# The first layers of two experts in the two halves of TensorE's rows, and a shift added behind the gates in four parts

## The chip, the cores and the metric

The kernel runs on one core of one Trainium2 chip. The metric is the device time of one execution in microseconds (us); a lower time is better. Times of the profile are those of one profiled execution, counted from the start of its span.

## What is computed

Two layers in post-norm form work on 2048 tokens of 128 features, `x = layernorm(x + f(x))` four times: a sparse attention, a mixture of eight experts with one expert per token, a gated linear recurrence (the scan), and a second mixture. The change lies in the second mixture, which the reference states so (cut to the core):

```python
spikes_enc = sigmoid(x @ enc_W + enc_b)                   # 128 -> 256
cont = spikes_enc @ s2c_W + s2c_b                         # 256 -> 64
logits = tanh(cont @ rW1 + rb1) @ rW2 + rb2               # 8 experts
probs = softmax(logits); topw, topi = top_k(probs, 2)
w = topw / topw.sum(-1)
gates = (one_hot(topi, 8) * w[..., None]).sum(1)
h = relu(einsum('nm,emh->enh', cont, We1) + be1)          # 64 -> 128, each expert
expert_out = einsum('enh,ehm->enm', h, We2) + be2         # 128 -> 64, each expert
out = einsum('enm,ne->nm', expert_out, gates)
spikes = sigmoid(out @ c2s_W + c2s_b)                     # 64 -> 256
y = layernorm(sigmoid(spikes @ dec_W + dec_b)) * ln_g + ln_b
```

The result of the layer is `layernorm(x + y)`. The first layer of an expert, the line with `We1`, sums over 64 features only.

## The kernel before

Each of the five engines has its own instruction list, written out by hand, and they meet through semaphores. The second mixture takes the 2048 tokens in four parts of 512, p = 0 to 3, with features along the partitions. On TensorE (`pe_mixture`) it has two loops. The first runs the stages `encode`, `compress`, `router`, `logits` and `logits_turned`, each one part behind the one before. `compress` writes the 64 features of `cont` twice, into partitions 0 to 63 and again into 64 to 127 of the tile `CT`. The second loop runs

```python
for t in range(7):
    for lag, stage in ((0, hidden), (1, expert), (2, spikes), (3, decode)):
        if 0 <= t - lag < 4:
            stage(t - lag)
```

so that TensorE's order is hidden(0), the turning of the gates, hidden(1), expert(0), hidden(2), expert(1), spikes(0), hidden(3), expert(2), spikes(1), decode(0), expert(3) and so on.

- `hidden(p)` (L1905) makes eight products, one per expert, of 512 columns each, into eight PSUM banks. One fp32 product is two passes of TensorE, so L1905 shows 16 MATMUL rows per part. The weights `We1` are a tile of 128 x 8 x 128: the real weights lie in partitions 0 to 63, zeros in 64 to 127, so that a product over all 128 rows gives the sum over 64. GpSimd writes the zeros (L2107) and TensorE waits for them once (`m_we1`).
- The bias and relu are done by ScalarE alone for p = 0 and by ScalarE (odd experts, L1978) and VectorE (even experts, L2067) in turn for the later parts.
- `expert(p)` (L1913) makes the second layers, two experts at a time in the two halves of the array's columns, into four banks. VectorE multiplies each bank with the gates `GB` (L2079) and adds up (L2085) to `OT`.
- `spikes(p)` (L1921) and `decode(p)` (L1930) follow, with ScalarE's sigmoids and VectorE's bias (L2089). Behind decode(3) come two layer norms on VectorE, ScalarE and GpSimd (`dve_twice`, `act_twice`, `pool_twice`).

The banks go round: of the eight, hidden(1) takes numbers 1 to 7 and 0, expert(0) 1 to 4, hidden(2) 5, 6, 7, 0 for experts 0 to 3 and 1 to 4 for experts 4 to 7, expert(1) 5, 6, 7, 0. A bank is taken again when its last reader has finished, so hidden(2) with experts 4 to 7 waits for VectorE's four gate products of part 0, and expert(1) for the relus of hidden(2).

Between the two loops VectorE computes the gates (`gates`, L2038 to L2059), a chain of small operations in which each waits for the one before; it ends with the tile `hg`, whose semaphore is `m_hg`. ScalarE's exponential (L1997) lies in the middle of that chain and ahead of the relus of hidden(0). TensorE turns `hg` (L1946), ScalarE copies it out (`gtT`), and SyncE's queue writes it to memory (`gt_d`) and reads it back eight times, each time spread over 64 partitions (L1846): two transfers of 512 KB for each part of `GB`.

GpSimd does three things in `pool_mixture`: it writes the zeros of `We1`; it adds the last norm's shift `ln_b` (tile `bet2`) to the layer's input `X0` for all tokens in one operation (L2110, output `XB`, 128 x 2048), as soon as the last part of the logits is out (`m_lg` at 4); and it runs its share of the final norms, which need `XB`.

The weights of the mixture are loaded by SyncE's queue during the first mixture, ahead of those of the scan (`sp_mixture_weights`, then `sp_scan`).

Of the kernel before, what the change touches and what calls it, by code (L numbers as in the profile page):

```python
# [10 lines left out]
ALU = mybir.AluOpType  # L11
# [4 lines left out]
NT = B * L // 128  # L16
# [1767 lines left out]
def mixture_weights(nc, ctx, m):  # L1784
    def sb(name, shape, dt=F32):
        return ctx.enter_context(nc.sbuf_tensor(name, shape, dt))

    m.Wen, m.ben, m.Wsc, m.bsc = sb("Wen", [128, 256]), sb("ben", [128, 2]), sb("Wsc", [128, 2, 2, 64]), sb("bsc", [128, 1])
    m.Wr1, m.br1, m.Wr2, m.br2 = sb("Wr1", [64, 64]), sb("br1", [64, 1]), sb("Wr2", [64, 8]), sb("br2", [8, 1])
    m.We1, m.be1, m.We2, m.be2 = sb("We1", [128, 8, 128]), sb("be1", [128, 8]), sb("We2", [128, 8, 64]), sb("be2", [128, 4])  # L1790
    m.Wcs, m.bcs, m.Wde, m.bde = sb("Wcs", [128, 256]), sb("bcs", [128, 2]), sb("Wde", [128, 2, 128]), sb("bde", [128, 128])
    m.gam2, m.bet2 = sb("lng", [128, 128]), sb("lnb", [128, 128])

MIX_LOADS = 2 + 2 * 3 + 13


def sp_mixture_weights(sp, s, m, a):
    def col(x):  # L1800
        return x.rearrange("(p o) -> p o", o=1)

    g = s["g_m"]
    sp.dma_start(m.Wen[:, :], a["enc_W"]).then_inc(g, 16)
    sp.dma_start(m.ben[:, :], a["enc_b"]).then_inc(g, 16)
    for k in range(2):
        sp.dma_start(m.Wsc[:, :, k, :], a["s2c_W"].rearrange("(k p) m -> p k m", p=128)).then_inc(g, 16)
        sp.dma_start(m.bsc[64 * k:64 * k + 64, :], col(a["s2c_b"])).then_inc(g, 16)
        sp.dma_start(m.Wcs[64 * k:64 * k + 64, :], a["c2s_W"]).then_inc(g, 16)
    sp.dma_start(m.We1[0:64, :, :], a["We1"].rearrange("e m h -> m e h")).then_inc(g, 16)  # L1810
    sp.dma_start(m.Wr1[:, :], a["rW1"]).then_inc(g, 16)
    sp.dma_start(m.br1[:, :], col(a["rb1"])).then_inc(g, 16)
    sp.dma_start(m.Wr2[:, :], a["rW2"]).then_inc(g, 16)
    sp.dma_start(m.br2[:, :], col(a["rb2"])).then_inc(g, 16)
    sp.dma_start(m.be1[:, :], a["be1"]).then_inc(g, 16)
    sp.dma_start(m.We2[:, :, :], a["We2"].rearrange("e h m -> h e m")).then_inc(g, 16)
    sp.dma_start(m.be2[:, :], a["be2"]).then_inc(g, 16)
    sp.dma_start(m.bcs[:, :], a["c2s_b"]).then_inc(g, 16)
    sp.dma_start(m.Wde[:, :, :], a["dec_W"].rearrange("(k p) d -> p k d", p=128)).then_inc(g, 16)
    sp.dma_start(m.bde[:, :], a["dec_b"].partition_broadcast(128)).then_inc(g, 16)  # L1820
    sp.dma_start(m.gam2[:, :], a["ln_g"].partition_broadcast(128)).then_inc(g, 16)
    sp.dma_start(m.bet2[:, :], a["ln_b"].partition_broadcast(128)).then_inc(g, 16)
# [32 lines left out]
def pe_mixture(pe, s, m, bank, freed):  # L1855
    def take(what, p, i=0):
        n = MIX_BANK[what, p, i]
        if n in freed:
            pe.wait_ge(*freed[n])
        return n, bank[n]  # L1860

    def encode(p):
        n, bk = take("xt", p)
        turned_tiles(pe, s, m, bk, p, 12 + p)
        freed[n] = s["xt"], 8 + p + 1
        if p == 0:
            pe.wait_ge(s["g_m"], 16 * MIX_LOADS)
        pe.wait_ge(s["xt"], 8 + p + 1)
        for k in range(2):
            n, bk = take("en", p, k)  # L1870
            pe.matmul(bk[:, :], m.Wen[:, 128 * k:128 * k + 128], m.XT[:, 512 * p:512 * p + 512], start=True, stop=True).then_inc(s["m_enm"], 1)  # L1871
            freed[n] = s["m_en"], 2 * p + k + 1

    def compress(p):
        n, bk = take("sc", p)
        pe.wait_ge(s["m_en"], 2 * p + 2)
        for k in range(2):
            t = pe.matmul(bk[:, :], m.Wsc[:, k, :, :].rearrange("p a m -> p (a m)"), m.EN[:, p % 2, k, :], start=(k == 0), stop=(k == 1))
        t.then_inc(s["m_scm"], 1)
        freed[n] = s["m_ct"], p + 1  # L1880

    def router(p):
        n, bk = take("r1", p)
        pe.wait_ge(s["m_ct"], p + 1)
        pe.matmul(bk[0:64, :], m.Wr1[:, :], m.CT[0:64, 512 * p:512 * p + 512], start=True, stop=True).then_inc(s["m_r1m"], 1)
        freed[n] = s["m_t1"], p + 1

    def logits(p):
        n, bk = take("r2", p)
        pe.wait_ge(s["m_t1"], p + 1)  # L1890
        pe.matmul(bk[0:8, :], m.Wr2[:, :], m.T1[:, p % 2, :], start=True, stop=True).then_inc(s["m_r2m"], 1)
        freed[n] = s["m_lt"], p + 1

    def logits_turned(p):
        n, bk = take("lt", p)
        pe.wait_ge(s["m_lt"], p + 1)
        for i in range(4):
            t = pe.transpose(bk[:, 8 * i:8 * i + 8], m.LT[:, p % 2, 128 * i:128 * i + 128], m.ident[0:8, 0:8])
        t.then_inc(s["m_ltm"], 1)
        freed[n] = s["m_lg"], p + 1  # L1900

    def hidden(p):
        for k in range(E1):
            n, bk = take("he", p, k)
            pe.matmul(bk[:, :], m.We1[:, k, :], m.CT[:, 512 * p:512 * p + 512], start=True, stop=True).then_inc(s["m_hem"], 1)  # L1905
            freed[n] = relu_done(s, p, k)

    def expert(p):
        for k in range(4):
            n, bk = take("ex", p, k)  # L1910
            for f in range(2):
                pe.wait_ge(*relu_done(s, p, 2 * k + f))
                t = pe.matmul(bk[64 * f:64 * f + 64, :], m.We2[:, 2 * k + f, :], m.HE[:, p % 2, 2 * k + f, :], start=True, stop=True)  # L1913
            t.then_inc(s["m_exm"], 1)
            freed[n] = s["m_pr"], 4 * p + k + 1

    def spikes(p):
        pe.wait_ge(s["m_ot"], p + 1)
        for k in range(2):
            n, bk = take("cs", p, k)  # L1920
            pe.matmul(bk[:, :], m.Wcs[:, 128 * k:128 * k + 128], m.OT[:, p % 2, :], start=True, stop=True).then_inc(s["m_csm"], 1)  # L1921
            freed[n] = s["m_sm"], 2 * p + k + 1

    def decode(p):
        n, bk = take("de", p)
        pe.wait_ge(s["m_sm"], 2 * p + 2)
        for i in range(4):
            o = slice(128 * i, 128 * i + 128)
            for k in range(2):
                t = pe.matmul(bk[:, o], m.SMx[:, p % 2, k, o], m.Wde[:, k, :], start=(k == 0), stop=(k == 1))  # L1930
        t.then_inc(s["m_dem"], 1)
        freed[n] = s["m_yb"], p + 1

    for t in range(8):
        for lag, stage in ((0, encode), (1, compress), (2, router), (3, logits), (4, logits_turned)):
            if 0 <= t - lag < 4:
                stage(t - lag)
    pe.wait_ge(s["m_we1"], 1)
    for t in range(7):
        for lag, stage in ((0, hidden), (1, expert), (2, spikes), (3, decode)):  # L1940
            if 0 <= t - lag < 4:
                stage(t - lag)
        if t == 0:
            n, bk = take("gt", 0)
            pe.wait_ge(s["m_hg"], 1)
            pe.transpose(bk[:, 0:128], m.hg[:, :, :, :].rearrange("p f k i -> p (f k i)"), m.ident).then_inc(s["m_gtm"], 1)  # L1946
            freed[n] = s["m_gtt"], 1


def relu_done(s, p, k):  # L1950

    if p == 0:
        return s["m_hea"], k + 1
    return (s["m_hea"], 8 + 4 * (p - 1) + k // 2 + 1) if k % 2 else (s["m_hev"], 4 * (p - 1) + k // 2 + 1)
# [148 lines left out]

def pool_mixture(g, s, m):
    g.wait_ge(s["g_m"], 16 * MIX_LOADS)
    g.wait_ge(s["ln_gg"], 6)
    g.memset(m.We1[64:128, :, :], 0.0).then_inc(s["m_we1"], 1)  # L2107
    g.wait_ge(s["m_we1"], 1)
    g.wait_ge(s["m_lg"], 4)
    g.tensor_tensor(m.XB[:, :, :], m.X0[:, :, :], m.bet2[:, :].unsqueeze(1).to_broadcast([128, NT, 128]), ALU.add).then_inc(s["n_xb"], 1)  # L2110
    g.wait_ge(s["n_xb"], 2)
    pool_twice(g, s, m, 16, m.gam2, m.XB)

# [8 lines left out]
m_en m_t1 m_gx m_hea m_sm m_y m_gtt""".split()  # L2122
DVE_SEMS = """prep_dve dve angle rt logit oh gs mx os y st ln_st ln_sh ln_nv
e_place e_xt e_ht w_v w_dve n_wg n_xp n_ga n_uv n_ev n_yv m_ct m_lt m_lg m_ge m_hg m_hev m_pr m_ot m_yb""".split()
POOL_SEMS = """pool blank zero src kt rotg e_one w_pool n_set n_xb ln_gg m_we1""".split()


def program(nc, x, a, f0, a1, f1, const, out):
    with ExitStack() as ctx:
        def sb(name, shape, dt=F32):  # L2130
            return ctx.enter_context(nc.sbuf_tensor(name, shape, dt))

        s = {n: ctx.enter_context(nc.semaphore(f"s_{n}")) for n in DMA_SEMS + PE_SEMS + ACT_SEMS + DVE_SEMS + POOL_SEMS}
        bank = [ctx.enter_context(nc.psum_tensor(f"bank{i}", [128, 512], F32)) for i in range(8)]
# [119 lines left out]
```

## Time and profile before

| what | value |
|---|---|
| time, median of 3 runs | 832.88 us (832.78 to 835.7) |
| time of the profiled execution | 835.57 us |
| its span, first to last instruction | 833.8 us |
| mean granted TensorE clock | 0.834 |
| TensorE busy (matmul) | 643.8 us, 77% |
| VectorE busy | 477.6 us, 57% |
| ScalarE busy | 351.2 us, 42% |
| GpSimd busy | 151.3 us, 18% |

The profiled execution takes 2.69 us more than the median; it is close to the slowest of the three runs. The page gives the busy time of each engine, the span in 40 slices, the chain of work that ended last, the costliest groups of instructions, and the DMA issues. PE is TensorE's matmul, PEld its weight loads, DVE is VectorE, ACT ScalarE, POOL GpSimd, SP SyncE. A granted clock of 1.0 is 2.4 GHz and of 0.5 is 1.2 GHz. The second mixture's stages lie in the last 120 us of the span.

### The profile page before, as it was taken

What the parts mean: (1) busy time and instruction counts of PE and PEld (TensorE: products, weight loads), DVE (VectorE), ACT (ScalarE), POOL (GpSimd) and SP (SyncE); (2) the same over time, 40 slices, a digit from 0 to 9 for tenths busy, and PEclk for the clock granted to TensorE, in tenths of its full rate; (3) what the DMA queues carried; (4) which work ended last, traced back from release to release, by engine and by line L of the source; (5) the groups of instructions that cost most, each with busy time, mean ns of one, the idle gap of its engine ahead of it and who ended that gap; (6) DMA issues with size and microseconds to landing.
All of it is one profiled execution on the core that took longest, in us unless ns stands there. A gap on an engine that the chain in (4) does not pass through costs nothing. (4 is left out here: it accounts for less than half of the span.)

```text
span 833.8 us, 17771 instructions
## 1 busy us (share of the span) xinstructions
PE 643.8 (77%) x6846; PEld 442.1 (53%) x6901; DVE 477.6 (57%) x1613; ACT 351.2 (42%) x973; POOL 151.3 (18%) x250
## 2 busy tenths in 40 slices
PE   4459896889968989698889536998893993598980
PEld 2236554665546746366566336787682593233350
DVE  1696845766657767568566332444437236335767
ACT  2535435464354654545544402333225135533345
POOL 1420006200053000350000061001335023011003
PEclk9659956989759998589899757999996597799995
DMA  8022020020200201002000162000131000003601
GB/s 283 0 78 77 2 78 1 3 78 2 78 1 2 78 2 52 28 2 79 2 3 3 42 207 85 2 26 17 27 84 51 0 2 0 0 1 78 127 1 51
DMA packets 23450, 36.10 MB, mean 43 GB/s; under 512 B 6724, under 2 KB 15048, under 8 KB 22344
## 3 DMA queue, kind: packets, MB, share of 16 engines
q1 hardware_dynamic: 21832, 32.73, 12.7%
q0 software_dynamic: 1536, 2.23, 0.9%
q8 instruction: 57, 0.93, 0.5%
q14 instruction: 25, 0.20, 0.1%
HBM read 29.54 MB, written 5.28 MB: 42 GB/s over the span
## 5 line engine op out<-in xcount | busy, mean ns | idle before, releaser
L689 ACT ACTIVATE P<-P,mx 128x256 f32<-128x256 f32 (+1 forms) x96 | 49.2, 513 | 141.0 <-DVE mx L882 141.0
L864 DVE TENSOR_TENSOR Gs<-bank,GT 128x512 f32<-128x512 f32 x96 | 66.1, 689 | 60.7 <-PE bank L450 56.4
L469 PE MATMUL bank<-KL,QT 128*128 128x128 f32 (+1 forms) x256 | 57.4, 312 | 15.0 <-ACT Vg L682 10.5
L450 PE MATMUL bank<-OH,KG 128*128 128x512 bf16 x155 | 49.2, 415 | 10.3 <-DVE mx L882 7.2
L469 PEld LDWEIGHTS bank<-KL,QT 128*128 128x128 f32 x256 | 45.8, 224 | 18.9 <-ACT Vg L682 6.4
L506 PE MATMUL bank<-C,P 128*128 128x128 f32 (+1 forms) x128 | 44.3, 346 | 7.5 <-ACT P L689 7.5
L500 PE MATMUL bank<-C,Gs 32*128 32x32 f32 x384 | 44.1, 237 | 3.3 <-ACT Vg L682 3.3
L678 ACT ACTIVATE PT<-bank 128x256 f32<-128x256 f32 (+1 forms) x128 | 44.2, 345 | 4.3 <-PE bank L508 3.2
L484 PE MATMUL bank<-Gs,QT 128*32 128x128 f32 x768 | 43.9, 303 | 0.0
L500 PEld LDWEIGHTS bank<-C,Gs 32*128 32x128 f32 x384 | 33.2, 146 | 17.9 <-issue 10.6
L877 DVE CUSTOM_DVE_ANT_0 P<-bank,C 128x256 f32<-128x256 f32 (+1 forms) x96 | 40.5, 422 | 3.2 <-PE bank L484 3.2
L1182 PE MATMUL bank<-PA,PB 128*128 128x128 f32 (+4 forms) x224 | 30.5, 293 | 14.3 <-POOL PB L1264 13.0
L978 POOL COPY SRC<-CK 128x128 f32<-128x128 f32 x4 | 1.2, 289 | 218.6 <-issue 139.8
L1182 PEld LDWEIGHTS bank<-PA,PB 128*128 128x128 f32 x224 | 28.9, 207 | 18.2 <-issue 13.7
L484 PEld LDWEIGHTS bank<-Gs,QT 128*32 128x32 f32 x768 | 15.7, 113 | 42.2 <-issue 40.3
L853 DVE TENSOR_SCALAR OH<-BC,C 128x512 bf16<-128x512 bf16 x96 | 34.8, 363 | 0.1
L506 PEld LDWEIGHTS bank<-C,P 128*128 128x128 f32 (+1 forms) x128 | 18.2, 142 | 24.7 <-issue 12.5
L1465 DVE COPY HT<-bank 128x512 f32<-128x512 f32 x23 | 15.9, 692 | 25.4 <-PE bank L1334 25.4
L1905 PE MATMUL bank<-CT,We 128*128 128x512 f32 x64 | 30.0, 625 | 0.0
L450 PEld LDWEIGHTS bank<-OH,KG 128*128 128x128 bf16 x192 | 18.6, 105 | 19.7 <-issue 10.8
L531 PE MATMUL bank<-CK,PT 128*32 128x32 f32 (+1 forms) x768 | 26.1, 211 | 3.3 <-DVE OH L853 1.6
L1227 DVE COPY PA<-bank 128x384 f32<-128x384 f32 (+1 forms) x18 | 10.8, 603 | 30.5 <-PE bank L1182 30.5
(348 smaller groups left out, 1630.8 us busy)
## 6 DMA issues: line engine op xcount, KB each, us to landing
BC<-idxd SPq DMA_DIRECT2D x8, 1536.0 KB, 6.3
GB<-gt_d SPq DMA_DIRECT2D x8, 512.0 KB, 14.1
W<-L_ffn_W SPq DMA_DIRECT2D x2, 1024.0 KB, 6.9
ys_d<-Ys SPq DMA_DIRECT2D x23, 64.0 KB, 1.5
xs_d<-zero SPq DMA_DIRECT2D x5, 256.0 KB, 7.2
XT<-x_features SPq DMA_DIRECT2D x4, 256.0 KB, 7.7
result<-X SPq DMA_DIRECT2D x4, 256.0 KB, 2.3
C<-shape_constants SPq DMA_DIRECT2D x1, 800.0 KB, 8.3
```

Of the source, the lines that this page charges most:

```text
L450: t = pe.matmul(bk[:, :], part, one, start=(n == 0), stop=(n == len(terms) - 1))
L469: t = pe.matmul(bk[:, 0:near], rows, m.KL[:, q, s0:s0 + near], start=True, stop=True)
L484: t = pe.matmul(bk[32 * j:32 * j + 32, 128:256], m.QT[:, q, 8 * tq + 32 * j:8 * tq + 32 * j + 32], m.Gs[:, f % SLOTS["Gs"], 128 * j:128 * ...
L500: t = pe.transpose(bk[:, 384 + 32 * j:416 + 32 * j], m.Gs[32:64, f % SLOTS["Gs"], 128 * j:128 * j + 128], ident[32:64, 32:64])
L506: t = pe.transpose(bk[0:near, 0:128], Py[:, 0:near], ident)
L678: act.activation(PTy[0:rows, 0:cols], bk[0:rows, 0:cols], ACT.Copy).then_inc(s["pt"], 1)
L689: act.activation(Pk, Pk if far else bank[RING["score", k]][:, 0:width], ACT.Exp, scale=SCALE, bias=m.mx[:, k % SLOTS["P"], 1:2], accum_out ...
L853: t = v.tensor_scalar(m.OH[:, slot, :], at, c("iotap")[:, few:few + 1], None, ALU.is_equal)
L864: v.tensor_tensor(m.Gs[:, f % SLOTS["Gs"], :].rearrange("p (t k) -> p t k", k=32), bank[RING["gather", k]][:, :].rearrange("p (t k) -> p t ...
L877: v.tensor_tensor_reduce(out=m.P[:, k % SLOTS["P"], 0:width], in0=bk[:, 0:width], in1=c(f"mask{16 * r if future else r % 4}"), scale=1.0, ...
L1182: t = pe.matmul(bk[:, o:o + 128 + w], lhs[:, g, 0:128], rhs[:, g, 0:128 + w], start=True, stop=True)
L1905: pe.matmul(bk[:, :], m.We1[:, k, :], m.CT[:, 512 * p:512 * p + 512], start=True, stop=True).then_inc(s["m_hem"], 1)
```

## The change

`We1` becomes a tile of 128 x 4 x 128: expert 2k in partitions 0 to 63 of slot k, expert 2k+1 in partitions 64 to 127. Two loads of 64 x 4 x 128 replace one of 64 x 8 x 128. `hidden` multiplies the half of the rows in which an expert's weights lie with the same half of `CT`; the zeros and TensorE's wait for them are gone. GpSimd adds the shift behind `m_hg` instead of behind the last logits, in four operations of 512 elements.

```diff
-    m.We1, m.be1, m.We2, m.be2 = sb("We1", [128, 8, 128]), sb("be1", [128, 8]), sb("We2", [128, 8, 64]), sb("be2", [128, 4])
+    m.We1, m.be1, m.We2, m.be2 = sb("We1", [128, 4, 128]), sb("be1", [128, 8]), sb("We2", [128, 8, 64]), sb("be2", [128, 4])
...
-MIX_LOADS = 2 + 2 * 3 + 13
+MIX_LOADS = 2 + 2 * 3 + 14
...
-    sp.dma_start(m.We1[0:64, :, :], a["We1"].rearrange("e m h -> m e h")).then_inc(g, 16)
+    for f in range(2):
+        sp.dma_start(m.We1[64 * f:64 * f + 64, :, :], a["We1"].rearrange("(k f) m h -> f m k h", f=2)[f]).then_inc(g, 16)
...
-            pe.matmul(bk[:, :], m.We1[:, k, :], m.CT[:, 512 * p:512 * p + 512], start=True, stop=True).then_inc(s["m_hem"], 1)
+
+            r = slice(64 * (k % 2), 64 * (k % 2) + 64)
+            pe.matmul(bk[:, :], m.We1[r, k // 2, :], m.CT[r, 512 * p:512 * p + 512], start=True, stop=True).then_inc(s["m_hem"], 1)
...
-    pe.wait_ge(s["m_we1"], 1)
...
-    g.wait_ge(s["ln_gg"], 6)
-    g.memset(m.We1[64:128, :, :], 0.0).then_inc(s["m_we1"], 1)
-    g.wait_ge(s["m_we1"], 1)
-    g.wait_ge(s["m_lg"], 4)
-    g.tensor_tensor(m.XB[:, :, :], m.X0[:, :, :], m.bet2[:, :].unsqueeze(1).to_broadcast([128, NT, 128]), ALU.add).then_inc(s["n_xb"], 1)
+
+    g.wait_ge(s["m_hg"], 1)
+    for p in range(4):
+        t = g.tensor_tensor(m.XB[:, 4 * p:4 * p + 4, :], m.X0[:, 4 * p:4 * p + 4, :], m.bet2[:, :].unsqueeze(1).to_broadcast([128, 4, 128]), ALU.add)
+    t.then_inc(s["n_xb"], 1)
```

GpSimd's list around the place, before and after (the difference; `gam` and `lng` are the scales of the third and fourth norm, `lnb` the shift of the last one, and the brackets hold the semaphores waited for):

```order
 L1762 TENSOR_TENSOR Y<-Y,XP 128x512 [waits s_ln_gg]
-L2107 MEMSET We 64x1024 [waits s_ln_gg,s_g_m]
-L2110 TENSOR_TENSOR XB<-X,lnb 128x2048 [waits s_m_lg,s_m_we1]
+L2111 TENSOR_TENSOR XB<-X,lnb 128x512 [waits s_m_hg,s_g_m]
+L2111 TENSOR_TENSOR XB<-X,lnb 128x512 x3
 L1760 TENSOR_TENSOR Y<-Y,lng 128x512 [waits s_ln_nv,s_ln_na,s_n_xb]
```

The zeros are gone, and the one addition behind `m_lg` has become four behind `m_hg`; what GpSimd does ahead and behind is the same. In SyncE's queue (digits of names are left out: `We` is `We1`, `Wr` the router's `Wr1`) the load of `We1` stands twice:

```order
 L1809 DMA Wcs<-L_ffn_c2s_W 64x256
-L1810 DMA We<-L_ffn_We 64x8x128
-L1811 DMA Wr<-L_ffn_rW 64x64
+L1811 DMA We<-L_ffn_We 64x4x128 x2
+L1812 DMA Wr<-L_ffn_rW 64x64
```

All later issues of that queue come one place further back. The lists of TensorE, VectorE and ScalarE keep their order; on TensorE the wait for the zeros is gone, and the products of L1905 take 64 rows.

## Rows read from the trace of the kernel before

**Rows 1.** The page, part 1: busy time, share of the span, instructions.

```profile
PE 643.8 (77%) x6846; PEld 442.1 (53%) x6901; DVE 477.6 (57%) x1613; ACT 351.2 (42%) x973; POOL 151.3 (18%) x250
```

**Rows 2.** The chain that ended last, 745 to 812 us: start, us, what.

```profile
748.37 4.38 DVE LG L2040
...
758.87 0.40 DVE hg L2059
...
759.70 6.87 PE bank L1905 x16
766.57 3.58 PE bank L1913 x16
...
777.22 3.58 PE bank L1913 x16
...
782.72 6.87 PE bank L1905 x16
...
809.48 0.69 DVE Y L2089
```

**Rows 3.** Timeline 747 to 775 us: start, us, engine, line, what, [idle before <-releaser].

```profile
747.64 8.83 PE L1905 MATMUL bank<-CT,We 128*128 128x512 f32 x16
...
748.09 4.50 POOL L2110 TENSOR_TENSOR XB<-X,lnb 128x2048 f32<-128x2048 f32 x1 [38.65 <-DVE LG L2033]
...
752.99 4.71 ACT L1978 ACTIVATE HE<-bank,be 128x512 f32<-128x512 f32 x8
...
753.72 0.29 DVE L2044 TENSOR_TENSOR LG<-LG,ls 128x128 f32<-128x128 f32 x1
...
759.40 0.30 PE L1946 MATMUL bank<-C,hg 128*128 128x128 f32 x1 [2.93 <-DVE hg L2059]
...
770.43 0.75 DVE L2079 SCALAR_TENSOR_TENSOR OT<-bank,be,GB 128x512 f32<-128x512 f32 x1 [3.93 <-DMA GB<-gt_d]
```

**Rows 4.** Timeline of VectorE, behind the gate products of part 0.

```profile
775.26 2.72 DVE L2067 TENSOR_SCALAR HE<-bank,be 128x512 f32<-128x512 f32 x4
```

**Rows 5.** The tile GB: its issues (ns min/median/max, first and last), and the landing.

```profile
L1846 SPq DMA_DIRECT2D GB<-gt_d x8: 617/1314/1625, 761.6 to 769.7; - x8
...
DMA to landing us min/median/max: 5.8/14.1/16.8
```

**Rows 6.** Timeline of TensorE, 64-row passes: one half alone, then both.

```profile
25.42 0.92 PE L338 MATMUL bank<-kiT,qiT 64*128 64x192 f32 x4
...
312.97 0.93 PE L338 MATMUL bank<-kiT,qiT 64*128 64x192 f32 x8
```

**Rows 7.** Stretches around the gates: us, busy by engine, granted clock, DMA, GB/s.

```profile
741.40:748.20 6.80, 6.22 (x28) 2.08 (x27) 3.18 (x10) 2.65 (x3) 0.11 (x1) 1.00 0.00 0
748.20:751.60 3.40, 3.40 (x6) 1.34 (x5) 3.37 (x2) 0.00 (x0) 3.40 (x1) 0.50 0.00 0
...
756.50:759.40 2.90, 0.00 (x0) 0.03 (x1) 2.48 (x10) 1.20 (x3) 0.00 (x0) 1.00 0.00 0
759.40:810.00 50.60, 50.04 (x193) 23.51 (x193) 30.75 (x44) 16.97 (x25) 0.00 (x0) 1.00 0.40 85
```

**Rows 8.** Timeline of TensorE, 64-row passes of 512 columns; then the stretches' clock.

```profile
328.32 2.07 PE L362 MATMUL bank<-WP,cqT 64*128 64x512 f32 x2
...
331.68 3.78 PE L362 MATMUL bank<-WP,cqT 64*128 64x512 f32 x4
...
331.70:338.50 6.80, 6.45 (x29) 2.56 (x26) 2.27 (x7) 1.90 (x7) 0.00 (x0) 0.50 0.46 179
```

**Rows 9.** Timelines of SyncE's queue, of weight loads and of GpSimd: the smaller edits.

```profile
617.48 0.65 SPq L1810 DMA_DIRECT2D We<-L_ffn_We  x1
...
630.93 0.14 PEld L1556 LDWEIGHTS bank<-C,Wg 128*128 128x128 f32 x1 [3.41 <-DMA bet<-L_attn_beta]
636.08 0.72 PEld L1539 LDWEIGHTS bank<-C,X 128*128 128x128 f32 x4 [5.02 <-issue]
...
815.61 1.32 POOL L1762 TENSOR_TENSOR Y<-Y,XB 128x512 f32<-128x512 f32 x1
```

More of the change, by code:

```diff
@@ L2124 @@
 e_place e_xt e_ht w_v w_dve n_wg n_xp n_ga n_uv n_ev n_yv m_ct m_lt m_lg m_ge m_hg m_hev m_pr m_ot m_yb""".split()
-POOL_SEMS = """pool blank zero src kt rotg e_one w_pool n_set n_xb ln_gg m_we1""".split()
+POOL_SEMS = """pool blank zero src kt rotg e_one w_pool n_set n_xb ln_gg""".split()
 def program(nc, x, a, f0, a1, f1, const, out):
```

## The prediction

> **What bounds the kernel now.** Read the page's busy shares first, then the chain that ended last, then the timeline where the chain changes engine. TensorE is busy 77% of the span and no other engine over 57% [rows 1], but the change touches only the second mixture, so its stretch decides. There the chain is VectorE's through the gates, with one odd piece of 4.38 us, and from the end of `hg` (758.87 + 0.40 = 759.27) TensorE's: hidden, expert, hidden, expert, with no wait named until the last bias at 809.48 [rows 2]. From 759.4 to 810 TensorE is busy 50.04 of 50.60 us at a clock of 1.0 [rows 7]. So two things count: when `hg` is ready, and how much TensorE has to do behind it.
>
> The odd piece is an addition of 128 x 128 on VectorE. The same form takes 0.29 us at 753.72; this one starts while GpSimd's `XB` addition runs (748.09, 4.50 us) and ends with it [rows 3]. Its excess is 4.37 - 0.29 = 4.08 us.
>
> **The change, part by part.**
>
> *Gates.* With `XB` behind `hg`, the addition takes 0.29 us and `hg` ends at 759.27 - 4.08 = 755.19. TensorE must then be free to turn it. Before, hidden(0) ends at 747.64 + 8.83 = 756.47 and TensorE stands idle for 2.93 us [rows 3]; at its old length it would be late. In halves, its 16 passes overlap two and two (next step), eight slots. At the low clock a 64-row pass of 512 columns takes (3.78 - 2.07)/2 = 0.855 us [rows 8], so all low it ends at about 747.6 + 7.2 = 754.8, still ahead of 755.19. ScalarE, whose eight relus take 4.71 us behind the exponential [rows 3], follows within 0.7 us of the last product and is free when the turned gates come. All 4.08 us count.
>
> *Do the halves overlap?* L338 shows it, products of 64 rows in the two halves. Four passes of one half alone took 0.92 us; eight of both halves, when both were ready, 0.93 us [rows 6]. The expert stage, 16 passes in halves of the columns, takes 3.58 us where hidden's 16 over the full array take 6.87 [rows 2]. I take 3.58 for hidden: 3.29 us less per part.
>
> The Trainium skill, TensorEngine Tiling (Array Packing), section Key Properties, says against this change that switching the tiling mode drains TensorE, and hidden and expert would now use different modes back to back. The trace agrees that little is lost: 3.58 against half of 6.87, 3.44, is 0.14 us for the two switches around an expert stage [rows 2]. By the rule, three more switches at that price would make the sum 0.4 us poorer.
>
> *What waits next.* The gates reach VectorE through memory. The first gate product waited 3.93 us for that transfer and started at 770.43, 11.16 us after `hg` [rows 3]; nothing on that way becomes shorter, so it now starts at 755.19 + 11.16 = 766.35. TensorE gets there early: hidden(1) from 755.6, expert(0) to 762.8, and the first four products of hidden(2) to 764.6. The other four need the banks of the gate products, and expert(1) those of hidden(2), whose even relus stand on VectorE behind all of part 0's gate work. That work took 775.26 - 770.43 = 4.83 us, a relu 2.72/4 = 0.68 [rows 3, 4]. So expert(1) starts at 766.35 + 4.83 + 0.7 = 771.9 instead of 777.22 [rows 2]: 5.3 us earlier. That is the 4.08 of the gates and only 1.2 of the 6.6 us that the halves save in hidden(1) and hidden(2); the rest becomes a wait.
>
> *Behind expert(1)* TensorE is again the bound: the last of the eight transfers is issued at 769.7 and lands at most 16.8 us later [rows 5], 786.5, 4.1 earlier now, and part 3 needs it after that. There hidden(3) brings 6.87 - 3.58 = 3.3 us [rows 2]. **Sum without the clock: 5.3 + 3.3 = 8.6 us.**
>
> *The clock.* Between 764.6 and 771.9 TensorE runs only eight passes on one half of the rows, some 3.4 us. What that does to the clock the trace shows only around. No loss: idle for 2.90 us before the gates were turned, it stayed at 1.0 [rows 7]. Loss: after 6.8 us with small products, busy 6.22, it fell to 0.5 for the 3.40 us from 748.2 [rows 7]; and with 64-row passes back to back it did not rise [rows 8]. The wait is longer than 2.9 us and holds just such passes, so I take the fall. A stretch of 3.4 us at half speed costs 1.7 us where TensorE is the bound, as it is in expert(1) and spikes(0). Ends: 0, and twice 1.7 for a low stretch as long as the 6.8 us read [rows 8]. **Sum: 8.6 - 1.7 = 6.9 us.**
>
> *The rest, costed at nothing.* Four parts of `XB` take 4 x 1.13 (4.50/4) to 4 x 1.32 us [rows 3, 9], done by 760.5; they are first read at 815.6 [rows 9]. Meanwhile VectorE has four relus that read PSUM, and then waits for the gates until 766.35; were one held for a part, 1.3 us would vanish in that wait. The zeros and their wait ended long before hidden(0). The second load of `We1` puts all later issues of SyncE's queue back by one issue, 0.65 us; TensorE waited at 630.93 for the last of them, `bet`, and was then idle for 5.02 us before its next work [rows 9]. Without that idle time it would cost 0.65.
>
> The profiled execution took 835.57 us, so the sum gives 828.7 for it. The median of the runs stands 2.69 us below that execution, and I subtract the same: 832.88 - 6.9 = **826.0 us**.
>
> **Rivals.**
>
> *The clock holds.* For it: the idle 2.90 us at 1.0, and the lone passes keep the engine half active. Against: the wait is twice as long. 832.88 - 8.6 = 824.3 us.
>
> *The gates' transfer does not hold TensorE.* Then each of three parts brings its 3.29 us: 4.08 + 9.9 = 14.0, 818.9 us. It needs the first transfers some 5 us sooner than 11.16 after `hg`, and nothing in the change touches them; the 3.93 us wait of the first gate product [rows 3] speaks against it. The Trainium skill's TensorEngine Tiling (Array Packing), Theoretical Speedup, gives up to 2x for a contraction of 64 or less; taken alone it leads to this case, and no row here shows it for a whole stage in halves of the rows.
>
> *The halves do not overlap* when each product has its own wait and bank. Hidden stays at 6.87, hidden(0) ends at 756.47, and only the idle 2.93 us are won: 829.9 us. Against it: rows 6.
>
> *Slower: products of 64 rows keep TensorE at 1.2 GHz.* For it: rows 8. From expert(1) on, the path is 809.48 + 0.69 - 777.22 - 3.29 = 29.7 us at full clock, and each us at half clock costs half a us. It decides from 17.2 us at the low clock on, where the 8.6 us are eaten; low to the end it gives 832.88 - 8.6 + 29.7 = 854.0 us. Against it: expert, spikes and decode use all rows, and 3.4 us of full-row passes raised the clock at 751.6 [rows 7].
>
> **How the numbers follow.** Forecast 0.50; the clock holds 0.25; the transfer does not hold 0.04; no overlap 0.07; low clock throughout 0.03; the remaining 0.11 is for a longer low stretch (8.6 - 3.4, 827.7 us) or a wait that I don't see. The range goes from 823.2 (the clock holds, and the transfer lands a us sooner) to 829.8 (the longer low stretch, and most of the 2.69 us between executions). It leaves out rivals two to four, 0.14. Half a per cent, 4.2 us, is about what a measurement of this kernel can tell from no change: 828.7 to 837.0. Faster: 0.46 of the forecast, since the spread may lift it over 828.7, 0.25, 0.04 and 0.06 of the remainder, 0.81; slower 0.03; the same 0.16.
>
> **What would show it.** Right: L2040's addition at 0.29 us; `hg` 4.1 us earlier; L1905's 16 passes in about 3.6 us at full clock; a wait of VectorE for `GB` longer than 3.93 us, and TensorE idle ahead of hidden(2)'s last four products; a granted clock of 0.5 in expert(1). Wrong: a hidden(1) of 7 us (no overlap), TensorE without a gap from 755 on (no wait), a clock of 0.5 in most of the stretch behind 772 (slower), or a VectorE addition as long as GpSimd's parts behind `hg`.

## The result and the profile after

The changed kernel takes 830.73 us in the median of 20 runs (826.23 to 834.96). The kernel before, run 20 times beside it, takes 838.7 us (832.1 to 840.95). The ratio over all runs is 0.9917, with a 95% interval from 0.9893 to 0.9941: between 4.9 and 9.0 us less out of 838.7. The two medians alone give 0.9905. The forecast, 826.0 out of 832.88, is a ratio of 0.9917 too; with an interval this wide, that the fourth digit agrees is luck. And 830.73 lies 0.9 us above the range given, which ends at 829.8, because the level from which it was counted, 832.88 us, was low: of the 20 runs of the kernel before only two are below it.

The profiled execution of the changed kernel has a span of 824.5 us and took 826.27 us. Its chain that ended last, with the columns of [rows 2] (start, us, what), answers to them:

```profile
745.39 0.30 DVE LG L2042
...
751.81 0.40 DVE hg L2061
...
755.18 8.13 DMA GB<-gt_d
...
766.26 3.46 PE bank L1908 x4
769.72 5.00 PE bank L1916 x16
...
776.63 3.63 PE bank L1908 x16
780.27 3.58 PE bank L1916 x16
...
800.16 0.69 DVE Y L2091
```
VectorE's addition, 4.38 us before, takes 0.30. Between the gates (751.81 + 0.40) and TensorE's work there is now a new link, 8.13 us of the transfer of the gates. Behind the gate products that waited for it, the last four passes of hidden(2), two products (L1908 is the line of the first layers, L1905 before), and expert(1) (L1916) are long, 3.46 and 5.00 us, and behind them TensorE's stages follow each other as before, with 3.63 instead of 6.87 us for hidden(3).

TensorE's timeline shows the same from its side:

```profile
752.34 0.30 PE L1948 MATMUL bank<-C,hg 128*128 128x128 f32 x1 [2.27 <-DVE hg L2061]
752.57 3.70 PE L1908 MATMUL bank<-CT,We 64*128 64x512 f32 x16
756.20 3.65 PE L1916 MATMUL bank<-HE,We 128*64 128x512 f32 x16
759.79 1.99 PE L1908 MATMUL bank<-CT,We 64*128 64x512 f32 x8
764.21 5.51 PE L1908 MATMUL bank<-CT,We 64*128 64x512 f32 x8 [2.44 <-DVE OT L2081]
769.65 5.07 PE L1916 MATMUL bank<-HE,We 128*64 128x512 f32 x16
```
The 16 passes of hidden(1) take 3.70 us from first start to last end. Expert(0) is over at 759.85, half of hidden(2) at 761.78, and then TensorE stands still for 2.44 us until the first gate product has emptied a bank; the other eight passes take 5.51 us. On VectorE, two rows of the timeline:

```profile
753.73 3.33 DVE L2069 TENSOR_SCALAR HE<-bank,be 128x512 f32<-128x512 f32 x4 [1.54 <-PE bank L1908]
763.41 0.75 DVE L2081 SCALAR_TENSOR_TENSOR OT<-bank,be,GB 128x512 f32<-128x512 f32 x1 [6.35 <-DMA GB<-gt_d]
```
VectorE waits 6.35 us for the gates, 3.93 before [rows 3]. The four relus of hidden(1) at 753.73 run at TensorE's pace, one each 0.86 us. Last, the clock of four stretches (columns as in [rows 7]; the clock is the third figure from the end):

```profile
752.30:765.60 13.30, 10.82 (x45) 3.94 (x45) 5.16 (x8) 4.41 (x7) 4.96 (x4) 1.00 0.62 137
765.80:769.20 3.40, 3.28 (x5) 1.00 (x4) 3.33 (x6) 0.69 (x1) 0.00 (x0) 0.50 1.04 220
769.20:772.50 3.30, 3.30 (x9) 1.00 (x10) 2.51 (x4) 1.97 (x2) 0.00 (x0) 0.50 1.06 217
772.60:800.00 27.40, 27.40 (x138) 14.26 (x134) 19.03 (x27) 9.92 (x15) 0.00 (x0) 1.00 0.17 35
```
It is 1.0 through TensorE's wait and for 1.4 us behind it, 0.5 from 765.8 to 772.5, in the last products of hidden(2) and the first half of expert(1), and 1.0 again up to the last decode.

### The profile page after: what moved, and what is told of

It is laid out like the page before. It is cut to its first block and busy times, and to the rows that moved or that the text cites. A ratio compares the mean times of both kernels' runs of the same rounds, so it can differ in the third digit from the quotient of the medians.

```text
span 824.5 us, 17827 instructions
## 1 busy us (share of the span) xinstructions
PE 642.1 (78%) x6901; PEld 439.0 (53%) x6901; DVE 472.8 (57%) x1613; ACT 351.5 (43%) x973; POOL 150.9 (18%) x252
## 5 line engine op out<-in xcount | busy, mean ns | idle before, releaser
L450 PE MATMUL bank<-OH,KG 128*128 128x512 bf16 x192 | 57.2, 410 | 5.9 <-DVE mx L882 5.9
L500 PEld LDWEIGHTS bank<-C,Gs 32*128 32x128 f32 x384 | 34.4, 152 | 18.7 <-issue 11.4
L508 PE MATMUL bank<-C,P 128*128 128x128 f32 x96 | 27.7, 289 | 0.0
L531 PEld LDWEIGHTS bank<-CK,PT 128*32 128x32 f32 (+1 forms) x768 | 23.5, 124 | 7.6 <-issue 3.3
```

What stands on the lines that cost most here:

```text
L450: t = pe.matmul(bk[:, :], part, one, start=(n == 0), stop=(n == len(terms) - 1))
L500: t = pe.transpose(bk[:, 384 + 32 * j:416 + 32 * j], m.Gs[32:64, f % SLOTS["Gs"], 128 * j:128 * j + 128], ident[32:64, 32:64])
L508: t = pe.transpose(bk[:, 128:256], Py[:, 128:256], ident)
```

## The experiments

Single executions of one kernel spread over nearly 9 us, more than the change brings, so each experiment is read by a stretch of its profile: from the start of VectorE's fourth copy of the logits to the start of the last bias of decode(3). What lies behind it is the same to 0.1 us in all of them.

| kernel | fourth copy | last bias | stretch, us |
|---|---|---|---|
| before | 747.75 | 809.48 | 61.73 |
| before, again | 747.11 | 810.35 | 63.24 |
| changed | 744.77 | 800.16 | 55.39 |
| changed, again | 753.07 | 808.73 | 55.66 |
| shift moved, no halves | 752.79 | 811.40 | 58.61 |
| halves, shift not moved | 749.15 | 808.34 | 59.19 |
| changed, gates loaded ahead | 749.27 | 797.02 | 47.75 |
| changed, shift in one piece | 752.25 | 807.89 | 55.64 |
| changed, full rows in the wait | 751.46 | 805.50 | 54.04 |
| changed, gates of part 0 in slices | 753.00 | 803.76 | 50.76 |
| the same, again | 752.92 | 802.85 | 49.93 |
| slices and full rows | 747.56 | 798.24 | 50.68 |
| gates of parts 0 and 1 in slices | 751.52 | 802.95 | 51.43 |

**The changed kernel again.** No edit.

> The changed kernel, unedited, for the spread. Measure: the stretch from the start of VectorE's fourth copy of the logits to the start of the last bias of decode(3): 809.48 - 747.75 = 61.73 us before, 800.16 - 744.77 = 55.39 us after, 6.34 us less. Theory: the gain lies in that stretch alone, so it comes again at 55.4 us, or at about 53.2 where the granted clock happens not to fall behind the wait for the gates; the whole time moves by 6 to 8 us against the kernel before on the same chip, though single executions of either spread over some 9 us. Rival: the stretch itself spreads by several us, and the profile showed one draw.

Measured: stretch 55.66 us, with the fall of the clock; ratio 0.9919 (0.9889 to 0.9949). The stretch came again to 0.3 us. The last logits, in code that no edit touches, came 8.3 us later than in the first profile. Two neighbouring stretches of the attention, each between the same two VectorE instructions (the 121st, 281st and 321st of the list), first in the first profile, then in the second:

```profile
56.03:105.78 49.75, 42.75 (x627) 28.98 (x626) 37.11 (x154) 21.13 (x77) 0.00 (x0) 0.90 0.09 34
105.78:131.91 26.13, 25.16 (x177) 14.77 (x177) 11.71 (x36) 12.67 (x33) 2.03 (x8) 0.52 0.18 62
```
```profile
56.73:109.88 53.15, 45.43 (x619) 31.25 (x626) 37.24 (x153) 21.46 (x77) 0.00 (x0) 0.83 0.09 32
109.88:133.17 23.29, 19.07 (x173) 11.26 (x177) 11.60 (x36) 12.55 (x33) 2.03 (x8) 0.77 0.18 69
```
The first piece took 49.75 us at a mean clock of 0.90 and 53.15 at 0.83; the next one 26.13 at 0.52 and 23.29 at 0.77. Where the low clock falls differs from one execution to the next, and with it the level.

**The kernel before again.** No edit.

> The kernel before, unedited, for a second profiled execution of it. Theory: what spreads between executions lies ahead of the change, so the stretch from the last logits to the last bias is 61.7 us again, within half a us, while the last logits come anywhere from 744 to 756 us after the start, later where the granted clock was low for longer ahead of it (252.6 us of 1.2 GHz and 747.75 us in the first profile). Rival: the first profile's stretch was a lucky or unlucky draw, and it moves by over 1 us too.

Measured: stretch 63.24 us, 1.5 more than in the first profile: the rival was right. The clock ahead of the turned gates and behind them, and TensorE's rows there:

```profile
756.10:758.30 2.20, 0.30 (x1) 0.00 (x0) 1.96 (x9) 1.02 (x2) 0.00 (x0) 1.00 0.00 0
758.50:761.80 3.30, 3.03 (x5) 1.51 (x6) 0.87 (x2) 0.28 (x1) 0.00 (x0) 0.50 0.07 20
```
```profile
758.77 0.45 PE L1946 MATMUL bank<-C,hg 128*128 128x128 f32 x1 [2.37 <-DVE hg L2059]
759.00 8.44 PE L1905 MATMUL bank<-CT,We 128*128 128x512 f32 x16
```
TensorE stood idle for 2.37 us ahead of the turning (2.93 in [rows 3]), and this time the clock fell; hidden(1) took 8.44 us instead of 7.03. So the first profile was a fast draw of the kernel before, and between second profiles the stretch differs by 7.6 us rather than 6.3.

**The shift alone.** GpSimd's addition behind the gates, no halves.

```diff
-    g.wait_ge(s["m_lg"], 4)
-    g.tensor_tensor(m.XB[:, :, :], m.X0[:, :, :], ...)
+    g.wait_ge(s["m_hg"], 1)
+    for p in range(4):
+        t = g.tensor_tensor(m.XB[:, 4 * p:4 * p + 4, :], m.X0[:, 4 * p:4 * p + 4, :], ...)
...
```

> The kernel before with GpSimd's addition behind the gates in four parts, and nothing else. Theory: VectorE's addition falls from 4.37 to 0.29 us, the gates are ready 4.1 us earlier, but hidden(0) at its old length ends some 1.2 us behind them, so the stretch (61.73 us before) loses only the 2.93 us that TensorE stood idle: 58.8 us. Rival: TensorE's order does not matter there and all 4.08 us come: 57.65 us.

Measured: stretch 58.61 us, 3.1 less than before, ratio 0.9955 (0.9929 to 0.9981). VectorE's addition took 0.29 us and the gates were ready 7.43 us behind the last logits instead of 11.5, but TensorE reached the turning only when hidden(0) was through. VectorE's addition, then TensorE:

```profile
753.41 0.29 DVE L2040 TENSOR_TENSOR LG<-LG,lm 128x128 f32<-128x128 f32 x1
```
```profile
752.68 8.83 PE L1905 MATMUL bank<-CT,We 128*128 128x512 f32 x16
761.35 0.27 PE L1946 MATMUL bank<-C,hg 128*128 128x128 f32 x1
```
No idle time stands behind the second row, so here TensorE was the later one. The shift alone is worth what TensorE stood idle, not the 4.1 us.

**The halves alone.** The changed kernel with GpSimd's addition as before.

```diff
-    g.wait_ge(s["m_hg"], 1)
-    for p in range(4): ...
+    g.wait_ge(s["m_lg"], 4)
+    g.tensor_tensor(m.XB[:, :, :], m.X0[:, :, :], ...)
```

> The changed kernel with GpSimd's addition in one piece behind the last logits, as before. Theory: VectorE's addition takes 4.4 us again, the gates come as late as before, and the halves bring only hidden(3)'s 3.3 us and about 1.2 us ahead of the first gate product, less some 2 us for a low clock: stretch 59 to 60 us, against 61.73 before and 55.39 with both. Rival: the halves bring their 3.3 us in each of three parts: 51.8 us.

Measured: stretch 59.19 us, ratio 0.9965 (0.9941 to 0.999). VectorE's addition again, and TensorE:

```profile
749.77 4.37 DVE L2042 TENSOR_TENSOR LG<-LG,lm 128x128 f32<-128x128 f32 x1
```
```profile
760.80 0.45 PE L1948 MATMUL bank<-C,hg 128*128 128x128 f32 x1 [5.90 <-DVE hg L2061]
761.18 6.61 PE L1908 MATMUL bank<-CT,We 64*128 64x512 f32 x16
```
The clock from the turning on (columns as in [rows 7]):

```profile
760.30:767.00 6.70, 6.20 (x15) 2.73 (x17) 2.15 (x4) 1.90 (x4) 0.00 (x0) 0.50 0.32 75
```
The addition took 4.37 us in each of the three profiles in which GpSimd's runs beside it. TensorE waited 5.90 us for the gates, and in this execution the clock fell there: hidden(1), in halves, took 6.61 us instead of 3.70. That loss vanished in VectorE's wait for the transfer, 3.62 us here; behind that wait the clock fell once more, and expert(1) took 5.07 us. The two parts bring 3.1 and 2.5 us alone and 6.3 together. That is 0.7 us more than their sum, and the stretch of the kernel before alone moved by 1.5 us between two executions; the ratios, 0.9955 and 0.9965 alone and 0.9917 together, simply add up. So these runs do not show that the parts need each other, though the shift alone did leave TensorE's hidden(0) as the later way.

**The gates loaded ahead.** The eight loads of `GB` read constants and start at the first logits. The gates are still computed, turned and written to memory, but not used.

```diff
+    sp.wait_ge(s["m_lg"], 1)
+    gv = const[0:128, 0:512].rearrange("(f k i) t -> f k i t", f=2, k=4)
+    for p in range(4):
...
     sp.wait_ge(s["m_gtt"], 1)
     sp.dma_start(m.gt_d, m.gtT[:, :]).then_inc(s["g_mg"], 16)
     sp.wait_ge(s["g_mg"], 16)
-    gv = m.gt_d.rearrange("(f k i) t -> f k (i t)", f=2, k=4)
-    for p in range(4):
...
```

> The changed kernel with the gate tile loaded from constants ahead of the gates, so that no product waits for the transfer; the computed gates are still turned and written out, but not used, so the result is another. Theory: the transfer takes the place of the shortened stages as the bound, 5 us of wait and some 2 us of low clock: without it TensorE runs through, expert(1) starts about 11 us behind the turned gates, the clock stays at 2.4 GHz and the stretch is 47.5 us (61.73 - 14.2). Rival: the wait costs only through the clock, and the stretch is 53.2 us.

Measured: stretch 47.75 us, ratio 0.9819 (0.9774 to 0.9863). TensorE runs through:

```profile
757.08 3.70 PE L1909 MATMUL bank<-CT,We 64*128 64x512 f32 x16
760.71 3.65 PE L1917 MATMUL bank<-HE,We 128*64 128x512 f32 x16
764.29 3.70 PE L1909 MATMUL bank<-CT,We 64*128 64x512 f32 x16
767.93 3.65 PE L1917 MATMUL bank<-HE,We 128*64 128x512 f32 x16
```
Hidden(1), expert(0), hidden(2), expert(1) without a gap, 3.6 us each. The wait and what hangs on it cost the changed kernel 55.39 - 47.75 = 7.6 us. The stretch is 14.0 us below the first profile of before, the sum of the prediction's second rival: that rival had the price right, for a kernel whose gates do not come through memory behind `hg`.

**The shift in one piece behind the gates.**

```diff
-    for p in range(4):
-        t = g.tensor_tensor(m.XB[:, 4 * p:4 * p + 4, :], ...)
-    t.then_inc(s["n_xb"], 1)
+    g.tensor_tensor(m.XB[:, :, :], ...).then_inc(s["n_xb"], 1)
```

> The changed kernel with GpSimd's addition behind the gates in one piece instead of four. Theory: behind the gates VectorE has only relus that read PSUM and then waits for the transfer, so the pieces don't matter: the stretch from the last logits to the last bias is that of the changed kernel, 55.4 to 55.7 us, the relus of hidden(1) take 0.75 us each and GpSimd about 4.5 us. Rival: GpSimd's operation holds a VectorE operation for all its time; then the first relu of hidden(1) takes some 3 us and hidden(1) or expert(0) comes later, though a delay under 4 us still vanishes in the wait for the gates.

Measured: one execution, stretch 55.64 us. GpSimd, then VectorE:

```profile
759.81 4.53 POOL L2110 TENSOR_TENSOR XB<-X,lnb 128x2048 f32<-128x2048 f32 x1 [48.08 <-DVE hg L2061]
```
```profile
761.20 3.33 DVE L2069 TENSOR_SCALAR HE<-bank,be 128x512 f32<-128x512 f32 x4 [1.54 <-PE bank L1908]
```
The four relus, which read PSUM, take 3.33 us as in the changed kernel, beside one operation of 4.53 us. The parts bring nothing; the place behind the gates does.

**Full rows in the wait.** Experts 4 to 7 of hidden(2) alone use padded weights `Wz`, loaded and zeroed far ahead.

```diff
...
+            if p == 2 and k >= 4:
+                lhs, rhs = m.Wz[:, k - 4, :], m.CT[:, 512 * p:512 * p + 512]
...
```

> The changed kernel in which the four products that TensorE runs during the wait for the gates (hidden(2), experts 4 to 7) take all 128 rows, with zeros in the weights of the second half; one load and one memset more, far ahead. Theory: the clock falls there because TensorE runs half of its rows with gaps; with all rows it holds, expert(1) takes 3.6 us instead of 5.1 and starts some 0.4 us sooner, and the stretch is 53.2 us (55.4 to 55.7 before this edit). Rival: the gaps make it fall, whatever the rows; the stretch stays at 55.4 to 55.7 us with a clock of 0.5 ahead of expert(1).

Measured: stretch 54.04 us, between the two theories; ratio 0.9899 (0.985 to 0.9949). The clock in and behind the wait, and TensorE:

```profile
772.40:775.70 3.30, 3.30 (x5) 1.25 (x4) 3.23 (x6) 0.69 (x1) 0.00 (x0) 0.50 1.03 219
775.90:779.20 3.30, 3.30 (x16) 1.06 (x16) 3.27 (x6) 1.97 (x2) 0.00 (x0) 1.00 1.05 215
```
```profile
771.08 5.40 PE L1913 MATMUL bank<-CT,Wz 128*128 128x512 f32 x8 [2.62 <-DVE OT L2087]
776.41 3.65 PE L1921 MATMUL bank<-HE,We 128*64 128x512 f32 x16
```
The clock fell as early as in the changed kernel, 21 us behind the last logits, so the fall does not need products of half the rows there. But it was up again at 775.9, and expert(1) took 3.65 us instead of 5.07. What the rows seem to decide is how long it stays low: 3.4 us in this one execution, 6.8 in the three of the changed code. Hidden(1) in halves, where the shift was not moved, points the same way without any gap: its paired passes ran at 0.5 from 761.18 to 767.1, while full rows at the same place of the kernel before (second profile) had 1.0 back at 761.8, after 3.4 us at 0.5. For the fall the rival holds in so far as the rows did not prevent it, for the rise the theory; what makes it fall stays open.

**The gates of part 0 in slices.** Four transfers per half, each bank's gates with a semaphore of its own; the other parts as before.

```diff
+    for k in range(4):
+        for q in range(2):
+            sp.dma_start(m.GB[64 * q:64 * q + 64, 0, k, :], gv[q][k, 0:512].partition_broadcast(64)).then_inc(s[f"g_mk{k}"], 16)
+    for p in range(1, 4):
...
+            if p == 0:
+                v.wait_ge(s[f"g_mk{k}"], 32)
...
```

> The changed kernel in which the gates of part 0 are read back in four slices, one per bank, each with its own semaphore, instead of two transfers for all four banks; the other parts as before. Theory: the first slice is a quarter of the bytes that the first gate product waited for, so that product starts about 7 us behind the gates instead of 11.2, TensorE's wait shrinks by about 3 us and the clock may hold; the stretch is 51 to 53 us. Rival: the transfers share one bandwidth and issue takes 0.6 us each, so part 1's gates land later than before and VectorE waits there; the stretch is 55 us or longer.

Measured: stretch 50.76 us, 4.6 below the changed kernel; ratio 0.9895 (0.9846 to 0.9944). The gate products that waited for a transfer, and TensorE:

```profile
766.38 0.75 DVE L2087 SCALAR_TENSOR_TENSOR OT<-bank,be,GB 128x512 f32<-128x512 f32 x1 [1.08 <-DMA GB<-gt_d]
767.92 0.75 DVE L2087 SCALAR_TENSOR_TENSOR PR<-bank,be,GB 128x512 f32<-128x512 f32 x1 [0.80 <-DMA GB<-gt_d]
...
769.98 0.75 DVE L2087 SCALAR_TENSOR_TENSOR PR<-bank,be,GB 128x512 f32<-128x512 f32 x1 [0.58 <-DMA GB<-gt_d]
...
777.65 0.75 DVE L2087 SCALAR_TENSOR_TENSOR OT<-bank,be,GB 128x512 f32<-128x512 f32 x1 [2.16 <-DMA GB<-gt_d]
```
```profile
768.03 3.88 PE L1911 MATMUL bank<-CT,We 64*128 64x512 f32 x14
...
779.07 4.81 PE L1911 MATMUL bank<-CT,We 64*128 64x512 f32 x16
```
The first product starts 5.9 us behind the gates instead of 11.2 (13.38 - 7.44, from the last logits), three of the four products wait 1.08, 0.80 and 0.58 us for their slice and the last one not at all, and the clock does not fall behind the gates. The rival is seen as well, smaller: part 1's gates came 2.16 us late, and hidden(3), whose banks hang on them, took 4.81 us instead of 3.70.

**The same once more**, for an interval.

> The gates of part 0 in slices once more, for an interval beside the two-part kernel on the same chip: stretch 50.8 us, some 11 us below the kernel before in the stretch and so in the whole time, a ratio near 0.987.

Measured: stretch 49.93 us, ratio 0.985 (0.9815 to 0.9886).

**Slices and full rows.** Both edits.

> Both edits, the gates of part 0 in slices and full rows for the four products of the wait. Theory: the stretch is 50 to 52 us and the whole time 10 us below the kernel before (ratio 0.988). Rival: the slices alone already keep the clock up, and the full rows add up to 1.8 us on TensorE: no better than the slices alone.

Measured: stretch 50.68 us, ratio 0.9877 (0.9841 to 0.9913). In the stretch it is no better than the slices alone, as the rival had it: behind the gates the clock fell in neither kernel, so there was no fall to shorten.

**Parts 0 and 1 in slices.**

```diff
+    for p in range(2):
+        for k in range(4):
...
+            if p < 2:
+                v.wait_ge(s[f"g_m{'kl'[p]}{k}"], 32)
...
```

> The changed kernel with the gates of parts 0 and 1 read back in four slices each. With part 0 alone in slices VectorE still waited 2.16 us for part 1's gates and hidden(3) took 4.81 us instead of 3.70, its banks coming late. Theory: part 1's first slice lands sooner, that wait and the 1.1 us of hidden(3) go, and the stretch is 49.6 us (50.76 with part 0 alone, 55.39 to 55.66 without). Rival: eight more issues of some 0.6 us push the transfers of parts 2 and 3 back, VectorE waits there, and the stretch is 50.8 us or more.

Measured: stretch 51.43 us, ratio 0.9843 (0.9807 to 0.9878). TensorE's expert(1) and hidden(3), then the clock in expert(1):

```profile
772.15 5.35 PE L1920 MATMUL bank<-HE,We 128*64 128x512 f32 x16 [0.27 <-DVE HE L2073]
...
779.35 3.70 PE L1912 MATMUL bank<-CT,We 64*128 64x512 f32 x16
```
```profile
772.50:775.70 3.20, 3.20 (x10) 0.97 (x8) 2.27 (x5) 1.40 (x2) 0.00 (x0) 0.50 0.82 219
```
Hidden(3) is back at 3.70 us, as the theory had it. But here the clock fell for 3.4 us in expert(1), which cost 1.7 us (5.35 against 3.65), though TensorE had stood idle for no more than 0.27 us at a time from hidden(1) on. So the stretch says nothing for or against the theory. The intervals of the three kernels with slices overlap. In the stretch they lie 4.0 to 5.7 us below the changed kernel and 10 to 13 us below the kernel before. In the whole time all four of their intervals lie below a ratio of 1, and two of the four still overlap that of the changed kernel.

## Why the prediction was right and wrong

**Gates, 4.08 us.** Right: 0.29 us, and `hg` 7.44 us behind the last logits instead of 11.52. That hidden(0) had to become shorter for all of it to count was right too (the shift alone brought 3.1 us). At the low clock throughout, eight slots of 0.855 us are 6.84 us, not the 7.2 of the prediction; hidden(0) took 5.40, since the clock was low for only 3.4 us of it.

**Halves overlap, 3.58 us for 16 passes.** Right: hidden(3) takes 3.63 us of the chain.

**The transfer as the next bound.** Right: first gate product 11.20 us behind `hg` (763.41 - 752.21), 11.16 forecast; 11.4 us in the changed kernel's second profile. Without the transfer the stretch is 47.75 us.

**The clock, 1.7 us.** Right in kind: it fell behind the wait in all three profiles of the changed code with the shift behind the gates. The term was somewhat small. Expert(1) took 1.4 us more (5.00 against 3.58), and the two last passes ahead of it were slow too, so it began 17.4 us behind `hg` (769.65 - 752.21) where 16.7 were forecast (771.9 - 755.19): 2.1 us. By the sum the stretch should be 61.73 - 6.9 = 54.8 us; it was 55.39 to 55.66. The sum also took the kernel before to keep its clock at this place, which the second profile of it did not: against that one the gain is 7.6 us, and that 6.9 lies between 6.3 and 7.6 is partly luck.

**The drain between tiling modes.** The Trainium skill's TensorEngine Tiling (Array Packing), Key Properties, states that a change of the tiling mode drains TensorE, and gives no price; the 0.4 us was the prediction's estimate from [rows 2], where 0.14 us for two switches would make 0.2 us for three. Hidden(1) to the first pass of expert(0) took 3.63 us (752.57 to 756.20), against 8 x 0.43 = 3.4 us for eight slots at [rows 2]'s 6.87/16. So a switch cost at most some 0.2 us here, and no run shows the drain by itself.

**The level.** Here the prediction failed: "The median of the runs stands 2.69 us below that execution, and I subtract the same". Three runs, two of them within 0.1 us of each other, were taken for the kernel's level, and 2.69 us for its spread. Twenty runs spread over 8.9 us around 838.7, and the three stand among the lowest six; the runs of the kernel before beside the experiments have medians of 838.47, 837.15 and 838.72. So the level was 5.8 us too low, and the range allowed for less than 2.69 us of spread. Counted from 838.7, the same 6.9 us give 831.8, 1.1 us from the measured median. What makes the level differ was seen in two executions of one program: the granted clock is low at other places of the attention. That the clock alone makes it was not tried, since no edit here holds it.

**The rivals.** "The clock holds" fell with the three profiles; "no overlap" with hidden at 3.63 us; "64-row products keep TensorE at 1.2 GHz" too, since the paired passes of hidden(1) to (3) ran at 1.0 except behind a wait, and in hidden(0) the clock, low from 745.2, was back at 1.0 at 748.7, before its end (5.40 us). Something of this rival is left: behind the idle time of the kernel without the moved shift, the clock stayed at 0.5 for 6.8 us, through nearly all of hidden(1)'s paired passes. The 6.8 us at 0.5 that spoke for it [rows 8] were not 64-row passes throughout: the four of L362 take 3.78 us of them.

## What to carry to other kernels

Before a stage is halved, follow the result that the next stage waits for, to its landing: here a transfer behind the gates, which lay under TensorE's work before and showed only as 3.93 us of VectorE's wait, took 7.6 of the 14 us that the edit could bring, and cutting its first part to the size of the first use gave 4.0 to 5.7 us of that back. Two edits that shorten two ways into the same stage are measured alone and together: here 3.1 and 2.5 us, and 6.3. And a change of under 1% is stated as a ratio to runs taken beside it: a level from three runs was off by nearly the size of the change.

## What was not expected of the hardware

- The same idle time did not always lower the clock: after 2.93 us of TensorE idle ahead of the turned gates it stayed at 1.0, after 2.37 us in another execution of the same program it fell to 0.5. With the gates of parts 0 and 1 in slices it fell although no idle time from hidden(1) on was over 0.27 us.
- A low clock ended sooner when the passes behind the gap used all rows: after 3.4 us (one execution), against 6.8 us with passes of 64 rows and gaps (three executions), and 6.8 us with paired 64-row passes without gaps (hidden(1), halves alone). It is no rule: in hidden(0) of the changed kernel paired passes had it back after 3.4 us.
- VectorE's addition with both inputs in SBUF lasted until GpSimd's operation beside it was over (4.37 us, in three profiles), while its relus, which read PSUM, kept TensorE's pace beside a GpSimd operation of 4.53 us.
